# Logits of the experts made in the stage in front, and the choice by comparisons over all tokens

## The diff under test

It has two parts. The logits are made by TensorE within the block in front: `norm_transpose` takes `logits` (the router, the semaphore of its transfer, its count, and a semaphore to count up) and puts eight products behind the turns of a batch (`choose`, two batches late where the loop still runs); `exponentials_and_features` puts four products for a chunk between the squarings or behind them. They go to bank 3. So the turning back has three banks where logits are made (`BACK`), the variances of `ffn2` go to banks 2 and 6, the gates' transposes to banks 4 to 7, and the row transposes of `ffn3` to banks 0, 1, 2 and 4. The router's transfer has a semaphore of its own.

The choice is made by operations over all tiles at once. `first_largest` takes the maximum of each eight, marks where it is reached, multiplies the marks with 8 to 1 (`rank8`, in place of `iota8`), takes the maximum of that, and compares: of equal values the first is marked. For the second choice the first is masked with a large negative number and the same is done again. In `ffn3` one choice is made.

```diff
-def norm_transpose(nc, t, sem, name, layer, shift, scale, load=None, clear=None):
+def norm_transpose(nc, t, sem, name, layer, shift, scale, load=None, clear=None, logits=None):
...
+    BACK = 4 if logits is None else 3
...
-                        if c >= 4:
-                            pe.wait_ge(s_add, c - 3)
+                        if c >= BACK:
+                            pe.wait_ge(s_add, c - BACK + 1)
                         for i in range(half):
-                            mm = pe.transpose(t.PS[:, c % 4, i * P:(i + 1) * P],
+                            mm = pe.transpose(t.PS[:, c % BACK, i * P:(i + 1) * P],
...
+                def choose(b):
+                    if logits is not None:
+                        pe.wait_ge(s_ht, 2 * b + 2)
+                        token_logits(pe, t, logits, t.HT, range(b * TILES, (b + 1) * TILES))
+
                 if add:
                     turn_back(0)
                 for b in range(BATCH):
...
                     if b:
                         turn(b - 1)
+                    if b > 1:
+                        choose(b - 2)
                 turn(BATCH - 1)
+                choose(BATCH - 2)
+                choose(BATCH - 1)
...
+def token_logits(pe, t, logits, src, tiles):
+
+    router, s_router, loaded, s_lg = logits
+    pe.wait_ge(s_router, loaded)
+    for i in tiles:
+        mm = pe.matmul(logits_of(t)[:, i, :], src[:, i * P:(i + 1) * P], router, start=True, stop=True)
+    mm.then_inc(s_lg, 1)
+
+
+def first_largest(dve, done, t, lg, best, code, chosen, work):
+
+    shape = [P, NT, EXPERTS]
+    done(dve.tensor_reduce(best, lg, AX, ALU.max))
+    done(dve.tensor_tensor(work, lg, bcast(best, EXPERTS), ALU.is_equal))
+    done(dve.tensor_tensor(work, work, t.rank8[:].unsqueeze(1).broadcast_to(shape), ALU.mult))
+    done(dve.tensor_reduce(code, work, AX, ALU.max))
+    return dve.tensor_tensor(chosen, t.rank8[:].unsqueeze(1).broadcast_to(shape), bcast(code, EXPERTS), ALU.is_equal)
...
-                for i in range(NT):
-                    mm = pe.matmul(logits_ps[:, i, :], src[:, i * P:(i + 1) * P], router, start=True, stop=True)
-                mm.then_inc(s_lg, 1)
                 pe.wait_ge(s_parts, 1)
...
-                dve.wait_ge(s_lg, 1)
+                dve.wait_ge(s_lg, parts)
...
-                for i in range(NT):
-                    last = dve.max(top[:, i], lg[:, i])
...
-                for i in range(NT):
-                    last = dve.max_index(where[:, i], top[:, i], lg[:, i])
-                done(last)
-                done(dve.tensor_copy(wheref[:], where[:, :, 0:2]))
...
+                done(first_largest(dve, done, t, lg[:], best[:], code[:], first[:], rest[:]))
+                done(dve.scalar_tensor_tensor(others[:], first[:], -3e38, lg[:], ALU.mult, ALU.add))
                 if kind == TOP2_SOFTMAX:
+                    done(dve.tensor_reduce(next_best[:], others[:], AX, ALU.max))
+                    done(dve.tensor_tensor(ratio[:], next_best[:], best[:], ALU.subtract))
+                done(first_largest(dve, done, t, others[:], next_best[:], code[:], second[:], rest[:]))
...
+                def choose(c):
+                    pe.wait_ge(s_xn, c + 1)
+                    token_logits(pe, t, logits, xn, range(4 * c, 4 * c + 4))
...
                 for c in range(4, NCH):
                     for k in range(4 * (c - 4), 4 * (c - 3)):
                         products(FIRST + k, r, r)
                         if k % 4 == 0:
                             if c + 1 < NCH:
                                 mean(c + 1)
                             variance(c)
+                        if k % 4 == 2:
+                            choose(c - 4)
+                choose(4)
+                choose(5)
                 pe.wait_ge(s_e, FIRST + SQUARINGS)
                 pe.matmul(ps[:, 0, :], r[:, 3, :], r[:, 4, :], start=True, stop=True).then_inc(s_mm, 1)
                 pe.wait_ge(s_e, FIRST + SQUARINGS + 1)
+                choose(6)
                 pe.matmul(ps[:, 1, :], r[:, 1, :], a[:, 0, :], start=True, stop=True).then_inc(s_mm, 1)
+                choose(7)
...
-                dve.wait_ge(s_lg, 1)
-                done(dve.tensor_tensor(lg[:], logits_ps, bias[:].unsqueeze(1).broadcast_to(shape), ALU.add))
-                for i in range(NT):
-                    last = dve.max(top[:, i], lg[:, i])
-                done(last)
-                for i in range(NT):
-                    last = dve.max_index(where[:, i], top[:, i], lg[:, i])
-                done(last)
-                done(dve.tensor_copy(wheref[:], where[:, :, 0]))
-                dve.tensor_tensor(mine[:], t.iota8[:].unsqueeze(1).broadcast_to(shape), bcast(wheref[:], EXPERTS),
-                                  ALU.is_equal).then_inc(s_m, 1)
+                dve.wait_ge(s_lg, BATCH)
+                done(dve.tensor_tensor(lg[:], logits_of(t), bias[:].unsqueeze(1).broadcast_to(shape), ALU.add))
+                first_largest(dve, done, t, lg[:], best[:], code[:], mine[:], work[:]).then_inc(s_m, 1)
```

More of the change, by code:

```diff
@@ L251, in sb @@
             return ctx.enter_context(nc.sbuf_tensor(f"{name}_{n}", s, dt))
-        lg, rest = sb("lg", shape), sb("rest", shape)
-        top, first, second = sb("top", shape), sb("first", shape), sb("second", shape)
-        where, wheref = sb("where", shape, U32), sb("wheref", [P, NT, 2])
+        lg, rest, others = sb("lg", shape), sb("rest", shape), sb("others", shape)
+        first, second = sb("first", shape), sb("second", shape)
+        best, next_best, code = sb("best", [P, NT]), sb("next", [P, NT]), sb("code", [P, NT])
         w = sb("w", shape)
@@ new lines, in _ @@
+                done(dve.tensor_tensor(first[:], first[:], second[:], ALU.add))
+                if kind == SOFTMAX_TOP2:
+                    done(dve.tensor_tensor(w[:], first[:], lg[:], ALU.mult))
+                dve.tensor_copy(g[:, :, 3], first[:])
+                done(dve.tensor_copy(g[:, :, 0], w[:]))
+                done(dve.tensor_tensor(rest[:], w[:], g[:, :, 0], ALU.subtract))
+                done(dve.tensor_copy(g[:, :, 1], rest[:]))
+                done(dve.tensor_tensor(w[:], rest[:], g[:, :, 1], ALU.subtract))
@@ L604, in ffn3 @@
         shape = [P, NT, EXPERTS]
-        lg, top, where, wheref = sb("lg", shape), sb("top", shape), sb("where", shape, U32), sb("wheref", [P, NT])
+        lg, work, best, code = sb("lg", shape), sb("work", shape), sb("best", [P, NT]), sb("code", [P, NT])
         mine = sb("mine", shape, BF16)
@@ L640, in ffn3 @@
         LOADED, WEIGHTS = 64, 16 * (3 + EXPERTS)
-        norm_transpose(nc, t, sem, NAME, 3, SHIFT_B, SCALE_B, load)
+        norm_transpose(nc, t, sem, NAME, 3, SHIFT_B, SCALE_B, load, None, (router[:], s_in, LOADED, s_lg))
         with nc.Block() as block:
@@ L1111, in ffn1 @@
     with ExitStack() as ctx:
-        router, _ = open_gates(nc, t, sem, "f1", d, ctx, d["L1_router"],
-                               lambda load, constants: norm_transpose(nc, t, sem, "f1", 1, SHIFT_B, SCALE_B,
-                                                                     load, constants))
-        route(nc, t, sem, "f1", t.HT, router, None, SOFTMAX_TOP2)
+        s_lg, _ = open_gates(nc, t, sem, "f1", d, ctx, d["L1_router"],
+                             lambda load, constants, logits: norm_transpose(nc, t, sem, "f1", 1, SHIFT_B, SCALE_B,
+                                                                            load, constants, logits))
+        route(nc, t, sem, "f1", None, SOFTMAX_TOP2, s_lg, BATCH)
         glu_experts(nc, t, sem, "f1", t.HT, t.YT, d["L1_w"], d["L1_b"])
@@ L1124, with exponentials_and_features @@
 THETA = 0.5
-def exponentials_and_features(nc, t, sem, xn, d, load, constants):
+def exponentials_and_features(nc, t, sem, xn, d, load, constants, logits):
     s_in, s_mm, s_e = sem("expm_loaded"), sem("expm_products"), sem("expm_vector_steps")
@@ L1148, in exponentials_and_features @@
         mean_ps = [t.PS[:, k, :] for k in range(2)]
-        var_ps = [t.PS[:, 2 + k, :] for k in range(2)]
+        var_ps = [t.PS[:, 2 + 4 * k, :] for k in range(2)]
         ps = t.PS[:, 4:6, :].rearrange("p b f -> p (b f)")[:, 0:2 * ROTATIONS * P].rearrange("p (m f) -> p m f", f=P)
@@ L1462, in ffn2 @@
         norm_transpose(nc, t, sem, "f2", 2, SHIFT_B, SCALE_B)
-        router, bias = open_gates(nc, t, sem, "f2", d, ctx, d["L2_router"],
-                                  lambda load, constants: exponentials_and_features(nc, t, sem, xn, d, load, constants),
-                                  d["L2_router_b"])
-        route(nc, t, sem, "f2", xn, router, bias, TOP2_SOFTMAX)
+        s_lg, bias = open_gates(nc, t, sem, "f2", d, ctx, d["L2_router"],
+                                lambda load, constants, logits: exponentials_and_features(nc, t, sem, xn, d, load,
+                                                                                          constants, logits),
+                                d["L2_router_b"])
```

(3 more changed lines are left out.)

92 lines of the change are left out of this document (34 added, 58 removed).

## The computation

```python
# layer 0: two of eight, weights by a softmax over the two
logits = jnp.einsum('btd,ed->bte', x, router_w)
top_vals, top_idx = jax.lax.top_k(logits, K)
top_w = jax.nn.softmax(top_vals, axis=-1)
# layer 1: softmax over all eight, then two of them
scores = jax.nn.softmax(xt @ gate_w.T, axis=-1)
top_vals, idx = jax.lax.top_k(scores, K)
# layer 2: as layer 0, with a bias, on tokens normalised once more (xn)
logits = xn @ moe_gate_w + moe_gate_b
# layer 3: one of eight
top1 = jnp.argmax(xf @ gate_w.T + gate_b, axis=-1)
```

## Baseline

| | us |
|---|---|
| median of 3 runs | 4901.8 (4894.93 to 4905.52) |
| the profiled execution | 4896.5 |
| its span, first to last instruction | 4894.8 |
| TensorE busy | 4164.5 (85%) |
| VectorE busy | 3141.2 (64%) |
| ScalarE busy | 2386.8 (49%) |
| GpSimd busy | 797.9 (16%) |

### Profiler output for the unedited kernel

The page is one execution under the profiler, slowest core; times in us unless marked ns, Lnnn a source line. Parts: engine busy times, 40 slices in busy tenths (PEclk is TensorE's granted clock), DMA queues, the critical chain, the costliest instruction groups (busy, mean ns, idle before and its releaser), DMA issues. The chain is left out here.

```text
span 4894.8 us, 67703 instructions
## 1 busy us (share of the span) xinstructions
PE 4164.5 (85%) x21727; PEld 2199.2 (45%) x21763; DVE 3141.2 (64%) x6705; ACT 2386.8 (49%) x4327; POOL 797.9 (16%) x809
## 2 busy tenths in 40 slices
PE   6999999999999999789499996994999975996037
PEld 4555555555555555434244443332343434443026
DVE  5666566656665666544688884756778868126944
ACT  3555555555555555434166673532666741442013
POOL 0000000000000000023222211322222110330224
PEclk9999999999999999899699997995889977997558
DMA  1000000000000000000132210002221200000023
GB/s 43 5 5 5 5 5 5 6 5 5 5 6 5 5 5 6 9 11 6 39 63 52 49 29 13 7 7 48 53 47 30 54 13 1 11 6 5 0 80 89
DMA packets 70705, 103.60 MB, mean 21 GB/s; under 512 B 16112, under 2 KB 53872, under 8 KB 65616
## 3 DMA queue, kind: packets, MB, share of 16 engines
q1 hardware_dynamic: 68032, 96.22, 8.8%
q0 software_dynamic: 2496, 5.18, 0.3%
HBM read 75.21 MB, written 27.16 MB: 21 GB/s over the span
## 5 line engine op out<-in xcount | busy, mean ns | idle before, releaser
L2004 ACT ACTIVATE a_p<-PS 128x512 f32<-128x512 f32 (+3 forms) x1536 | 671.7, 492 | 344.1 <-PE PS L1895 335.1
L2341 ACT ACTIVATE a_p<-PS,a_nmax 128x1024 f32<-128x1024 f32 x520 | 580.7, 1117 | 478.7 <-DVE a_nmax L2398 465.6
L2398 DVE TENSOR_REDUCE a_nmax<-PS 128x1 f32<-128x1024 f32 x520 | 637.0, 1225 | 253.8 <-PE PS L2255 251.2
L2078 DVE TENSOR_REDUCE a_nmax<-PS 128x2 f32<-128x1024 f32 (+3 forms) x640 | 572.6, 904 | 166.2 <-PE PS L1905 161.7
L2281 PEld LDWEIGHTS PS<-ident,a_p 128*128 128x128 f32 x4096 | 451.5, 141 | 312.4 <-issue 241.3
L2281 PE MATMUL PS<-ident,a_p 128*128 128x128 f32 x4096 | 550.6, 277 | 12.5 <-issue 11.8
L2268 PE MATMUL PS<-a_blk,a_vst 128*64 128x512 f32 x2048 | 545.3, 616 | 0.0
L2438 DVE COPY a_blk<-PS 128x512 f32<-128x512 f32 x512 | 352.2, 688 | 188.5 <-PE PS L2281 186.4
L1895 PE MATMUL PS<-a_qs,a_ks 64*128 64x512 f32 (+3 forms) x1536 | 416.5, 458 | 46.2 <-ACT a_p L2004 43.6
L2228 POOL TENSOR_TENSOR a_diag<-ident,a_rec 128x1024 f32<-128x1024 f32 x64 | 121.5, 1898 | 1816.0 <-DVE a_rec L2405 1816.0
L1932 PE MATMUL PS<-a_p,a_vst 128*32 128x256 f32 (+2 forms) x4608 | 394.3, 416 | 16.4 <-ACT a_at L2012 15.3
(11 more groups left out here) (359 smaller groups left out, 5766.6 us busy)
## 6 DMA issues: line engine op xcount, KB each, us to landing
a_qs<-a_split SPq DMA_DIRECT2D x128, 128.0 KB
a_ks<-a_split SPq DMA_DIRECT2D x128, 128.0 KB
a_wqk<-in_L_qk SPq DMA_DIRECT2D x33, 256.0 KB, 2.7
a_split<-a_high SPq DMA_DIRECT2D x32, 256.0 KB, 4.3
a_split<-a_low SPq DMA_DIRECT2D x32, 256.0 KB, 4.9
f_w<-in_L_w SPq DMA_DIRECT2D x32, 128.0 KB, 2.1
a_qs<-a_nmaxt SPq DMA_DIRECT2D x256, 4.0 KB
f_sel_f<-in_gate_rows SPq DMA_DIRECT2D x3, 1024.0 KB, 4.8
```

Of the source, the lines that this page charges most:

```text
L2004: act.activation(probs[:, x % RING, j, 0:WIDTH[s]], filled(("T", it, s, j))[:, 0:WIDTH[s]], ACT.Exp, scale=scale).then_inc(s_tf, 1)
L2078: last = dve.tensor_reduce(nm[:, it % 2, place, 2 * p:2 * p + 2, i % 4], ps[:, :, 0:rest], AX, ALU.max, negate=True)
L2341: act.activation(probs[c][:, j, i, :], score_ps[n % 2], ACT.Exp, bias=nmax[:, NS * c + n:NS * c + n + 1], accum_out=sums[:, c, n:n + 1]).t ...
L2398: dve.tensor_reduce(nmax[:, NS * c + n:NS * c + n + 1], score_ps[n % 2], AX, ALU.max, negate=True).then_inc(s_mx, 1)
```

## On the chip

Change in run time: -0.8%.

The changed kernel takes 4860.78 us in the median of four runs (4858.34 to 4869.4), beside 4903.14 us for the kernel before, timed with it: a ratio of 0.992, with a 95% interval from 0.9903 to 0.9937. Timed again later, with seven runs of it, it was 4857.43 us and 0.9929 (0.9904 to 0.9954). The forecast was 4863 us, range 4848 to 4874, faster. The profiled execution took 4858.34 us, 38.2 us less than that of before.

The account below looks back on a forecast made before the run. At the feed-forward joints, logits, choice, gates and experts were taken as one chain with one engine working at a time. Gains of 7.8 + 8.3 + 13.8 + 6.6 = 36.5 us from 4899.7 us gave 4863 us, range 4848 to 4874.

Parts of the forecast that it names:

- The choice: Choice in ffn0, ffn1, ffn2: whole-size operations replace searches, gaining 2.3 us each in ffn0 and ffn2, 2.8 in ffn1.
- The logits in ffn0 and ffn1: Logits made among the norm's turns, in TensorE's idle time, so VectorE reads them 5.5 us sooner in each layer.
- `choose(0)` hidden: In ffn0's norm, the first eight tiles of logits fit TensorE's 4.91 us idle before turn 2 and cost nothing.
- turn 3 late: In ffn0's norm, the last turn starts 2.28 us late because `choose(1)` stands ahead of it.
- ffn2: Logits among the squarings gain 12.1 us, less 0.6 for `choose(0)`, plus 2.3 from the choice: 13.8 us.
- squarings at the lower clock: Rival in ffn2's exponentials: three more groups of squarings at the lower clock cost 8.3 us, giving 4871 us; 9%.
- ffn3: Counting starts 6.6 us sooner, bound by TensorE's queue of transposes and gate products, which hides most of the choice's saving.
- The edits at nothing: Three banks for turning back, the router's own semaphore, and gates' transposes in banks 4 to 7: all costed at nothing.
- The sum: Gains of ffn0 7.8, ffn1 8.3, ffn2 13.8 and ffn3 6.6 us together make 36.5 us.
- Full clock in the tails: Rival: the clock rises before `choose(2)`, so 16 tiles take half of 6.90 us in three layers; 4853 us; 12%.
- The slower rival: Expert stages after the choice stay longer at the lower clock, 35 us in each of three costing 53 us; 4916 us; 2%.

Follow-up runs that it names:

- the run with the split queue: Against the changed kernel, ffn3's counting put ahead of half of the row transposes, and GpSimd's scatter waiting group by group: 4865.95 us (one run).
- the run with fillers: Against the changed kernel, TensorE also transposes its identity while waiting in the norms of ffn0, ffn1 and ffn3: 4863.52 us median, ratio to before 0.9914.

## Afterwards

### Why the prediction was right, point by point

**The choice** (5.7 us for 8.05, 5.0 for 7.81): measured 5.72 and 5.03. Twelve whole-size operations start 0.45 to 0.46 us apart, the masking with two operations in one instruction took 0.42 us, like its nearest row. The five reductions of ffn0 took 0.42 us each, no more than the comparisons and products of this shape in f32. That is contrary to what the Trainium skill says (VectorE: DVE Perf Modes, Rules for kernel authors), where `tensor_reduce` is VectorE's slowest operation; the rows decide, and the edit lost nothing by it.

**The logits in ffn0 and ffn1** (5.5 us each): from the stage's first transfer VectorE's first read moved from 45.14 us (2077.47 less 2032.33) to 38.82 (2070.36 less 2031.54) in ffn0, 6.3 us. The order of events was right, `choose(0)` hidden, turn 3 late, `choose(2)` and `choose(3)` at the end at the lower clock. Mis-sized was the stepping: the prediction laid busy times end to end (2.14 us for a turn, 3.45 for a batch), but in the rows a group starts before the one in front has ended: 1.94 us from turn 2 to `choose(1)`, 3.27 to turn 3, 1.74 to the tail. Those three differences are 0.20 + 0.18 + 0.40 = 0.78 of the 0.8 us. With the choice, ffn0 gained 8.9 us (7.8 expected) and ffn1 9.1 (8.3).

**ffn2** (13.8 us): 140.64 us in two blocks became 125.82, a gain of 14.8. The choice gave 2.3 of it (8.05 us became 5.71), as expected. From ScalarE's last shift to VectorE's first read 14.14 us became 2.25, a gain of 11.9 (12.1 expected). The rest is in the squarings: the last shift ended 108.97 us after the block's begin in place of 109.55, 0.6 us sooner, where the prediction had it 0.6 us later for `choose(0)`. That group met the higher clock; the lower one came at `choose(3)` to `choose(5)` instead, where VectorE waited 1.36 and 1.45 us. The term that was mis-sized is thus this 0.6 us, by the reading of where in the squarings the clock would be low: that was taken from one execution, and it moves. That the exponentials took 108.94 us before and 109.04 after is chance: each of the two executions had one such stretch, at different places, and the third of the changed kernel had none and took 106.30. The rival "squarings at the lower clock" (4871 us) is real in kind: five of the other kernels' executions had 112.7 us or more in this block, one of them in the kernel with no logits there at all; it needs no product among the squarings.

**ffn3** (6.6 us): to the first fetch of the experts 99.99 us became 93.37 from the stage's first transfer, 6.62 us; both blocks together gained 7.3. The bound was named right: the counting was released by TensorE's own queue 3.7 us behind VectorE's choice. That the number came out to a tenth is luck, since two misses cancel: the block began 7.7 us later than before, not 8.36, and the transposes and gate products held the counting for 7.39 us, not 6.87. The run with the old choice (1.2 us lost, where 2.3 to 3.3 were lost elsewhere) and the run with the split queue (4.0 us won) show that from both sides.

**The edits at nothing**: with three banks the sixth of the eight groups turned back waits 2.50 us for an addition, and no one waits for it, since the turn behind it idles another 4.30 us for VectorE:

```profile
2036.74 1.12 PE L213 MATMUL PS<-ident,YT 128*128 128x128 f32 x4 [2.50 <-DVE X L146]
2042.16 2.14 PE L223 MATMUL PS<-ident,YT 128*128 128x128 f32 x8 [4.30 <-DVE YT L179]
```

**The sum and the rivals.** 36.5 us expected, 40.1 us in the touched blocks, 38.2 us between the two profiled executions, 42 us between the medians. The small miss upwards in the blocks (0.7 to 1.1 us in each layer) was partly taken back in these two executions by attention1 (7.7 us longer; attention2 was 3.7 and all the rest 2.0 us shorter). That 4863 lies only 2.2 us from the measured 4860.8 is partly luck: the gain was 6 us too small against the medians, and the time it was taken from, 4899.7 us, was 3.4 us below the median of 4903.1 us that the changed kernel was timed beside. Full clock in the tails did not happen (0.50, 6.83 us), but it can: see the run with fillers. The slower rival did not: the blocks of the experts took 246.42 us for 245.73 in ffn0, 222.62 for 223.20 in ffn1 and 241.47 for 242.56 in ffn2.

### What to carry to other kernels

Where a short run of products stands alone between two blocks, hand them to the block in front, in the idle stretches of the engine that makes them, and look what is left as a tail behind the last input: that tail is the price, and smaller portions shrink it. Before a choice is made faster, look which queue its consumer stands in; in ffn3 the faster choice was worth 1.2 us until the counting was put ahead of half of the transposes, which was worth four more. A sum that fits does not show that its terms do: look at it layer by layer. When a gain is under one per cent, compare the lengths of the touched blocks between traces, since the total mixes them with what an untouched block does at another clock.

### What was not expected of the hardware

The same 4176 products of attention1 took between 518.0 and 532.6 us of TensorE, and the block between 589.9 and 603.4 us, with the mean granted clock between 0.93 and 0.90: a spread almost as large as the gain of the change in ffn2. And a TensorE that works nearly without a gap is no sure way to 2.4 GHz: with the same fillers the 16 tiles of logits ran at a mean clock of 0.95 in ffn0, 0.93 in ffn3 and 0.50 in ffn1. What decides between these was not found.
